# Loading the first attention's unit 0, and making its first pass and maxima, during the last rounds of the front stage

## The diff under test

Two units' query and key tiles, one tile of values and the tile of partial maxima are allocated outside of both stages. The front stage gets new steps. From round 34 on, SyncE issues 20 loads, two a round: the main rows, remaining rows and values of unit 0 and the main rows of unit 1. In rounds 45 to 57 there are 44 first products, each with its reduction: 32 of unit 0 and 12 of unit 1. They use the two PSUM banks that held the contexts. In round 54 unit 0's maxima are turned. The four rows of maxima are written by SyncE after its last round. To make room, several small tiles of the front stage move into `bias_raw`, and `val` moves into `qkv_raw`. The attention stage then begins with unit 0's second pass. Its SyncE loads unit 2 first, then the values, then units 3 and 4. The second attention (f2) is as before.

```diff
+ROWS, MAXIMA = (0, 64), 2 * DH
...
+def first_units(nc, tag, ctx):
+
+    def sb(name, shape, dt=F32):
+        return ctx.enter_context(nc.sbuf_tensor(f"{tag}_{name}", shape, dt, side="right"))
+
+    return {"qs": [sb(f"ready_qs{i}", [P, 2, T], BF16) for i in range(2)],
+            "ks": [sb(f"ready_ks{i}", [P, 2, T], BF16) for i in range(2)],
+            "va": sb("ready_va", [P, T // P, 2, 32]), "pm": sb("ready_pm", [P, 2, T // P, 2])}
+
+
+def main_rows(q, k, qk_d, u, query_tokens):
+
+    for h in range(2):
+        of_q, of_k = qk_d[0, 2 * u + h, :, :, 0:query_tokens], qk_d[1, 2 * u + h]
+        yield k[ROWS[h]:ROWS[h] + 64, 0], of_k[0:2].rearrange("(o b) d t -> o (b d) t", o=1).broadcast_to([2, 2 * DH, T])
+        for part in range(2):
+            yield (q[ROWS[h] + 32 * part:ROWS[h] + 32 * part + 32, 0],
+                   of_q[part:part + 1].broadcast_to([2, DH, query_tokens]))
+
+
+def rest_rows(q, k, qk_d, u, query_tokens):
+
+    for h in range(2):
+        of_q, of_k = qk_d[0, 2 * u + h, :, :, 0:query_tokens], qk_d[1, 2 * u + h]
+        yield q[ROWS[h]:ROWS[h] + 32, 1], of_q[0:3:2]
+        for r, part in enumerate((2, 0)):
+            yield k[ROWS[h] + r * DH:ROWS[h] + (r + 1) * DH, 1], of_k[part]
...
+
+    QT, SIDES, AHEAD = T // P, 4 * (T // P), 12
+    FETCH, FETCHES = 34, 20
+    sides_in = {45: 2, 46: 2, 47: 3, 48: 3, 49: 4, 50: 4, 51: 4, 52: 5, 53: 5, 54: 3, 55: 3, 56: 3, 57: 3}
+    TURNED_AT = SIDES + 3
+    assert sum(sides_in.values()) == SIDES + AHEAD
+
+    def sides(r):
+
+        start = sum(n for at, n in sides_in.items() if at < r)
+        return range(start, start + sides_in.get(r, 0))
 
...
+        steps += [("fetch", i) for i in range(2 * (r - FETCH), 2 * (r - FETCH) + 2) if 0 <= i < FETCHES]
+        steps += [("side", j) for j in sides(r)[:2]]
...
+        steps += [("reduce", j) for j in sides(r)[:2]]
+        steps += [("side", j) for j in sides(r)[2:4]]
...
+        steps += [("reduce", j) for j in sides(r)[2:4]]
+        steps += [("side", j) for j in sides(r)[4:]]
...
+        steps += [("reduce", j) for j in sides(r)[4:]]
+        steps += [("largest", 0)] * (SIDES - 1 in sides(r))
+        steps += [("maxima", 0)] * (TURNED_AT - 1 in sides(r))
...
@@ -287,9 +368,34 @@
                     wait_read(sp, ("val", n))
                     sp.dma_start(group_view(v_d, n // 2), val[:, :, :]).then_inc(val_out, 16)
 
+            def fetch(i):
+                if i == 0:
+                    for s in parts_out:
+                        sp.wait_ge(s, PER * 96)
+                    sp.wait_ge(val_out, PER * 16)
+                    sp.wait_ge(ready_set, 2)
+                n, m = divmod(i, 6)
+                if n < 3:
+                    at = n // 2
+                    rows = rest_rows if n == 1 else main_rows
+                    dst, a = list(rows(ready["qs"][at], ready["ks"][at], qk_d, at, T))[m]
+                    sp.dma_start(dst, a).then_inc(rest_in if n == 1 else side_in[at], 16)
+                else:
+                    sp.dma_start(ready["va"][:, :, m, 0:DH], v_d[0:T, m * DH:(m + 1) * DH].rearrange("(k p) d -> p k d", p=P)
+                                 ).then_inc(va_in, 16)
+
+            def store_maxima(_):
+                sp.wait_ge(side_neg, 1)
+                for dst, a in maxima_rows(ready["qs"][0], sneg, QT):
+                    sp.dma_start(dst, a).then_inc(side_rows, 16)
+
             go({"project": lambda t: store_group(t // K4) if t % K4 == K4 - 1 else None, "norm2": store_source,
                 "rotate": lambda m: store_parts(m, ((0, hi_ready),)),
-                "split": lambda m: store_parts(m, ((1, mid_ready), (2, lo_ready))), "values": store_values})
+                "split": lambda m: store_parts(m, ((1, mid_ready), (2, lo_ready))), "values": store_values, "fetch": fetch})
+            store_maxima(0)
+            sp.wait_ge(rest_in, 6 * 16)
+            sp.wait_ge(va_in, 2 * 16)
+            sp.wait_ge(side_rows, 4 * 16)
             sp.wait_ge(src_out, NG * 16)
             sp.wait_ge(val_out, NG * 16)
             for s in parts_out:
...
+            nc.gpsimd.memset(ready["va"][:, :, :, :], 0.0).then_inc(ready_set, 1)
+            pool.wait_ge(ready_set, 1)
+            nc.gpsimd.memset(ready["va"][:, :, :, DH:DH + 1], 1.0).then_inc(ready_set, 1)
+            for n, rows in enumerate(rows_of_ones(ready["ks"][0]) + rows_of_ones(ready["ks"][1])):
+                pool.wait_ge(ready_set, 2 + n)
+                nc.gpsimd.memset(rows, 1.0).then_inc(ready_set, 1)
+            pool.wait_ge(ready_set, 6)
...
+            def reduce(j):
+                n = j % SIDES
+                dve.wait_ge(side_made, side_place(j) + 1)
+                nc.vector.tensor_reduce(ready["pm"][:, n % 2, n // 4, n // 2 % 2:n // 2 % 2 + 1], side_bank(side_place(j))[:, :], AX.X,
+                                        ALU.max).then_inc(side_read, 1)
+
+            def largest(_):
+                dve.wait_ge(side_read, SIDES)
+                of_heads = smx[:, :].rearrange("p (h q) -> p h q", h=2)
+                nc.vector.tensor_reduce(of_heads, ready["pm"][:, :, :, :], AX.X, ALU.max, negate=True).then_inc(side_largest, 1)
+                nc.vector.tensor_copy(identb[:, :], ident[:, :]).then_inc(identb_ready, 1)
+                dve.wait_ge(side_largest, 1)
+                nc.vector.tensor_copy(spair[:, :, 0], of_heads).then_inc(side_parts, 1)
+                dve.wait_ge(side_parts, 1)
+                nc.vector.tensor_tensor(spair[:, :, 1], of_heads, spair[:, :, 0], ALU.subtract).then_inc(side_parts, 1)
+
...
+            def side_free(n):
+
+                if n - 2 == TURNED_AT:
+                    pe.wait_ge(side_neg, 1)
+                elif n >= 2:
+                    pe.wait_ge(side_read, n - 1 - (n - 2 > TURNED_AT))
+
+            def side(j):
+                u, n = divmod(j, SIDES)
+                p, half, h = n // 4, n // 2 % 2, n % 2
+                if j == 0:
+
+                    pe.wait_ge(ctx_ready, NG // PER * 4)
+                if n == 0:
+                    pe.wait_ge(side_in[u], 6 * 16)
+                side_free(side_place(j))
+                rows = slice(ROWS[h], ROWS[h] + 4 * DH)
+                nc.tensor.matmul(side_bank(side_place(j))[:, :], ready["qs"][u][rows, 0, p * P:(p + 1) * P],
+                                 ready["ks"][u][rows, 0, half * G:(half + 1) * G], start=True, stop=True).then_inc(side_made, 1)
+
+            def maxima(_):
+                pe.wait_ge(side_parts, 2)
+                pe.wait_ge(identb_ready, 1)
+                side_free(TURNED_AT)
+                nc.tensor.transpose(side_bank(TURNED_AT)[0:4 * QT, 0:P // 2].bitcast(BF16),
+                                    spair[:, :, :, :].rearrange("p h s q -> p (h s q)"), identb[:, :]).then_inc(side_made, 1)
...
-    ROWS, MAXIMA = (0, 64), 2 * DH
+    U0, MAINS = (1, 2) if ready else (0, 0)
...
-        before = [("first", 0, j) for j in range(FIRSTS)] + [("maxima", 0)] + [("first", 1, j) for j in range(LEAD * PER_STEP)]
+        before = [] if ready else ([("first", 0, j) for j in range(FIRSTS)] + [("maxima", 0)]
+                                   + [("first", 1, j) for j in range(LEAD * PER_STEP)])
...
-            load(0)
+            load(MAINS)
             for b in range(NV):
                 load_values(b)
-            for u in range(1, 3):
+            for u in range(MAINS + 1, 3):
                 load(u)
-            max_rows(0)
+            if not ready:
+                max_rows(0)
             for u in range(3, NB):
...
+                    pool.dma_start(dst, a).then_inc(rest_in[u % NB], 16)
+
+            if not ready:
+                load_rest(0)
+                values(0)
+                pool.wait_ge(va_ready, 1)
+                set_rows(1)
             load_rest(1)
+            if ready:
+                set_rows(2)
             load_piece(0)
             load_piece(1)
             values(1)
             for i in range(2, NB):
-                pool.wait_ge(va_ready, i)
-                set_rows(i)
+                pool.wait_ge(va_ready, i - U0)
+                if i > MAINS or not ready:
+                    set_rows(i)
                 load_rest(i)
                 values(i)
 
...
-            negatives(0)
+            if not ready:
+                negatives(0)
...
+            if not ready:
+                for j in range(FIRSTS):
+                    reduce_first(("first", 0, j))
+                largest(0)
+                split_maxima(dve, nc.vector, 0)
             dve.wait_ge(ident_in, 16)
             nc.vector.tensor_copy(identb[:, :], ident[:, :]).then_inc(identb_ready, 1)
-            for j in range(LEAD * PER_STEP):
-                reduce_first(("first", 1, j))
+            if not ready:
+                for j in range(LEAD * PER_STEP):
+                    reduce_first(("first", 1, j))
             for u in range(units):
...
```

(89 more changed lines are left out.)

39 lines of the change are left out of this document (24 added, 15 removed).

## What the kernel has to compute

```python
x = L0_attn_a_x                                  # (4, 1024, 256)
x = x + attn_a(layernorm(x))                     # linear attention: softmax on q and k over 16 features
x = x + ffn(layernorm(x))                        # softmax attention over 16 heads of 16, then experts
x = x + attn_b(layernorm(x))                     # attention across the 4 batches, with relative positions
x = x + ffn(layernorm(x))

# the first part of ffn, which the change touches
q = apply_rope((src @ Wq)...); k = apply_rope((src @ Wk_c @ Wk)...); v = (src @ Wv_c @ Wv)...
attn = softmax(einsum('bhqd,bhkd->bhqk', q, k) / sqrt(16))
sa = einsum('bhqk,bhkd->bhqd', attn, v)
```

## Baseline

| what | before |
|---|---|
| time, median of 3 runs | 2315.35 us (2312.06 to 2316.86) |
| profiled execution | 2313.44 us, span 2311.7 us on its slowest core |
| TensorE matmul busy | 1953.2 us (84%) |
| VectorE busy | 1532.1 us (66%) |
| ScalarE busy | 1019.0 us (44%) |
| GpSimd busy | 817.1 us (35%) |
| spans of the eight cores | 2297.0 to 2311.7 us, granted clock 0.908 to 0.915 |

### Its profile

How to read it: one execution, slowest core, us unless ns; L and a number is a source line. 1 busy time by engine, 2 the same in 40 slices (tenths; PEclk the granted TensorE clock), 3 DMA queues, 4 the chain that set the end, 5 groups by cost and what they waited for, 6 DMA issues and landing times. The chain is left out here.

```text
span 2311.7 us, 33920 instructions; the slowest of 8 cores (2297.0 to 2311.7 us)
## 1 busy us (share of the span) xinstructions
PE 1953.2 (84%) x12162; PEld 1216.6 (53%) x12162; DVE 1532.1 (66%) x3214; ACT 1019.0 (44%) x1526; POOL 817.1 (35%) x952
## 2 busy tenths in 40 slices
PE   5899838999999999996738999999759998537868
PEld 5788712333233233223627888898657777412256
DVE  5897638999999999991753544454347776436533
ACT  3454524778777777774522212222132221106720
POOL 3356864233222122100451424243354441255310
PEclk9999956999999999997868999999879999658979
DMA  4024552222211111104431100100040000233110
GB/s 123 1 65 123 171 138 86 61 69 74 70 42 56 53 42 56 34 2 120 154 127 46 38 26 28 35 24 26 15 140 21 18 18 12 87 115 99 51 45 9
DMA packets 116731, 145.62 MB, mean 63 GB/s; under 512 B 22516, under 2 KB 91380, under 8 KB 115926
## 3 DMA queue, kind: packets, MB, share of 16 engines
q1 hardware_dynamic: 92982, 106.66, 15.0%
q0 software_dynamic: 23584, 36.80, 5.5%
HBM read 94.02 MB, written 49.03 MB: 62 GB/s over the span
## 5 line engine op out<-in xcount | busy, mean ns | idle before, releaser
L1249 DVE TENSOR_REDUCE f_fa_pm<-f_fa_ring 128x1 f32<-128x512 f32 x1152 | 718.3, 684 | 83.7 <-PE f_fa_ring L1318 79.0
L1208 ACT ACTIVATE f_fa_probs<-f_fa_score 128x1024 f32<-128x1024 f32 x576 | 561.9, 1022 | 215.9 <-PE f_fa_score L1343 213.1
L1318 PE MATMUL f_fa_ring<-f_fa_ks,f_fa_qs 64*128 64x512 bf16 x1152 | 304.6, 401 | 66.1 <-DMA f_fa_qs<-ffn_qk 55.5
L1343 PE MATMUL f_fa_score<-f_fa_qs,f_fa_ks 64*128 64x512 bf16 (+1 forms) x2304 | 319.0, 383 | 28.9 <-issue 15.1
L1357 PE MATMUL f_fa_acc<-f_fa_probs,f_fa_va 128*32 128x512 f32 (+1 forms) x2560 | 316.8, 567 | 2.2 <-ACT f_fa_probs L1208 1.1
L1318 PEld LDWEIGHTS f_fa_ring<-f_fa_ks,f_fa_qs 64*128 64x128 bf16 x1152 | 85.1, 94 | 389.4 <-DVE f_fa_pm L1249 260.6
L1343 PEld LDWEIGHTS f_fa_score<-f_fa_qs,f_fa_ks 64*128 64x128 bf16 (+1 forms) x2304 | 112.8, 96 | 141.9 <-issue 39.8
L1896 POOL TENSOR_TENSOR fe_hl<-fe_v,fe_hh 128x384 fp32r<-128x384 f32 x88 | 88.8, 1016 | 102.5 <-ACT fe_hh L1935 102.3
L1977 DVE SCALAR_TENSOR_TENSOR fe_acc<-fe_ex,fe_row,fe_acc 128x256 f32<-128x256 f32 x132 | 63.9, 484 | 87.1 <-PE fe_ex L2052 84.0
L1149 POOL COPY f_fa_va<-f_fa_values 128x256 f32<-128x256 f32 x40 | 15.8, 395 | 298.6 <-PE f_fa_acc L1357 273.7
L2742 POOL TENSOR_TENSOR ra_prod<-ra_q 128x1024 f32<-128x1024 f32 x32 | 72.6, 2270 | 101.9 <-ACT ra_q L2783 101.3
(11 more groups left out here) (450 smaller groups left out, 4441.8 us busy)
## 6 DMA issues: line engine op xcount, KB each, us to landing
ffn_qk<-fr_parts SPq DMA_DIRECT2D x96, 128.0 KB, 2.3
f_fa_ks<-ffn_qk SPq DMA_DIRECT2D x80, 128.0 KB
f_fa_raw<-w POOLq DMA_DIRECT2D x20, 512.0 KB, 6.1
fe_row<-sorted_rows SPq DMA_DIRECT2D x11, 780.0 KB, 4.4
f_fa_qs<-ffn_qk SPq DMA_DIRECT2D x128, 64.0 KB
f_fa_ks<-ffn_qk POOLq DMA_DIRECT2D x160, 32.0 KB, 3.1
f_fa_values<-ffn_values SPq DMA_DIRECT2D x5, 1024.0 KB, 12.2
fr_x<-x SPq DMA_DIRECT2D x8, 512.0 KB, 9.6
```

The source lines that it names most:

```text
L1208: nc.scalar.activation(probs[n % 4][:, :, :], score[n % 2][:, :, :], ACT.Exp, scale=SCALE).then_inc(exp_done, 1)
L1249: nc.vector.tensor_reduce(pm[:, j % 2, j // 4, j // 2 % 2:j // 2 % 2 + 1], bank(x)[:, :], AX.X, ALU.max).then_inc(ring_read, 1)
L1318: nc.tensor.matmul(bank(x)[:, :], qs[u % NB][rows, 0, p * P:(p + 1) * P], ks[u % NB][rows, 0, half * G:(half + 1) * G], start=True, stop=T ...
L1343: mm = nc.tensor.matmul(score[n % 2][:, h], ks[u % NB][rows, part, k * P:(k + 1) * P], qs[u % NB][rows, part, queries], start=part == 0, s ...
```

## Forecast, written ahead of the run

Bounds: full GpSimd in the front's last rounds, and the attention prelude's path of loads, first pass, maxima and products, with GpSimd's prelude the next limit. 30 - 4 - 3 - 3 = 20 us gives 2295 us, range 2284 to 2308.

## Timing with the edit

Change in run time: +0.56%.

The changed kernel takes 2330.06 us (median of 7 runs, lowest 2322.01), the kernel before 2313.94 us (median of 7, lowest 2312.06). The ratio is 1.0056, with a 95% interval of 1.0031 to 1.0082. It is slower by about 13 us, where 20 us less was forecast.

A forecast was written before the change was run, and what follows sets the result against it.

The forecast's parts named there:

- nearly fill [VectorE's] idle time: Front's last rounds: the 44 reductions, 0.6 us each, are 26 us on VectorE and nearly fill its idle time.
- 4 us for a later front: Front: GpSimd's feeding products wait behind some reductions and 20 loads share SyncE's queue with the stores; estimated cost 4 us.
- The way to the other side: Front: 13 rounds stretch by 2 us or more, fetches delay stores, over 30 us later, about 2320 us; slower: chance 0.04.
- The fetches it also blamed: SyncE's queue in the front: the 20 early loads delay the stores, part of the front ending over 30 us later.
- The gain at attention's start: Attention's prelude: unit 1's maxima split moves from 389.3 to 359 us, a gain of 30 us.
- its limit: Attention's prelude: GpSimd splits unit 1's maxima only after filling and loading units 1 to 4; TensorE waits at step 5.
- The rows of maxima behind the last store: End of the front: four rows of maxima are issued after its last store, costing 3.27 us, 3 in the sum.
- The slower steps after the split: Attention, after unit 1's split: TensorE idles before it, then steps run at a lower clock, estimated cost 3 us.

## Afterwards

### Why the prediction was wrong

**The main cause.** On core 1, the 44 early products and their reductions make the front stage end 28.3 us later, and this eats the 26.3 us that the shorter start of attention gives. Nearly all of it belongs to the reductions and the waits for them: with the early loads alone the front ended 0.8 us earlier than before the change and the kernel took 2289.18 us; with the products but without their reductions it ended 3.2 us later (2295.42 us); with both it ends 28.3 us later, and the median time is 2330.06 us, against 2313.94 before.

**The step that failed** is the sentence that the reductions "nearly fill [VectorE's] idle time", with an estimate of 4 us for a later front. It measured 28.3 us. Two things were wrong in it. VectorE's idle time, about half of the last rounds, was not free: TensorE's products, VectorE's multiplication and GpSimd's rotation form one chain through every round, each engine goes through its work in program order, and a reduction put ahead of a multiplication delays GpSimd once GpSimd has caught up. GpSimd, full before, waited for VectorE for 4.29, 9.31 and 12.94 us ahead of the last three of its steps that read VectorE's multiplications. And a third side product in a round has to wait for a reduction, since only two banks are there, with the front's own products behind it on TensorE: TensorE stood idle for 20.5 us in such waits. The same 44 products and reductions, never three in a round and begun nine rounds earlier, cut these waits to 4.1 us, ended the front 10.3 us sooner and made the kernel 0.48% faster than before the change (2308.05 us). Spread with three in rounds 38 to 41 they ended it 7.9 us later than the change does. So it counts where the work stands. But the third product is not all of the cost: without any, the front still ended 18.0 us later than before the change. TensorE waited 4.2 us there for the early loads and 4.7 us for ScalarE's copy of the turned maxima, and how the rest divides between the reductions' own time, the waits and the lower clock is not shown.

**The way to the other side was the real one.** The prediction named it, rounds that stretch by 2 us or more each until the front ends 30 us later, and gave a slower kernel a chance of 0.04. The attention stage's first instruction did slip by 30.6 us. The stretch grew with the number of side products: none in rounds 45 and 46, which have two each, 4.2 us in rounds 47 and 48 together, 12.9 in rounds 53 and 54. The fetches it also blamed had no part in the changed kernel: the loads alone cost nothing that shows.

**The gain at attention's start was sized nearly right, and its limit half seen.** The forecast was that unit 1's maxima would be split 30 us sooner after the stage's start, held by GpSimd's filling and loading of buffers. Measured on core 1, the distance from GpSimd's first instruction to the split fell from 68.5 to 42.3 us, a gain of 26.3. Most of what is missing is that the tile of values arrived 23.0 us after GpSimd's first instruction, where it was 20.6 before. That GpSimd alone was the limit is not so. With GpSimd's rows and loads moved ahead of the values, the split came 11.0 us sooner and unit 2's maxima 3.9 us later than without the move. SyncE was still issuing the loads of unit 4 when unit 1's maxima were ready, so their rows were issued at 391.7 us, against 392.1 without the move. Two queues end at about the same time there.

**The small terms held.** The rows of maxima behind the last store were put at 3 us and cost 2.3. The slower steps after the split, at a lower clock, were put at 3 us. From the split of unit 1's maxima to the copy of unit 2's it took 2.2 us more than before (26.0 against 23.8), with TensorE idle and its granted clock at 0.50 from 380 to 390 us. The sum on core 1 is 28.3 + 2.3 - 26.3 + 2.2 = 6.5 us: unit 2's maxima are copied at 416.9 us instead of 410.4, the last unit's 6.9 us later, and the core's span is 8.3 us longer.

**What stays open.** The ratio of 1.0056 is 13 us (7 to 19 by its interval), more than the 4.5 to 9.6 us by which the attention stage ended later on the six cores whose clock was not lowered in it. On core 0 the span grew by 11.8 us and the attention stage ended 4.5 us later; on core 1 it was 8.3 and 6.9. The rest arises in later stages, whose code the change leaves alone, and no experiment isolated it. Part of it may be the difference between executions.

### What to carry to other kernels

An engine that is idle half of the time in a stage is not free if each round's chain runs through it: before filling its gaps, follow the chain and put the new work where no engine later in the chain waits for what stands behind it. With two buffers between two engines, two items a round can be nearly free (16 of them, in rounds 43 to 50, cost nothing in one arrangement and 2 us in another), while more make the two engines take turns. When such work is moved to earlier rounds, see that its inputs are there: here its first item then waited 4 to 5 us for its loads. When work moves from a stage's start to the stage before, look for the second and third queue that ends at the same time, for they bound what can be won.

### What the runs showed of the hardware

TensorE's granted clock fell where its work had gaps, in both kernels. The windows are of core 1, the first two before the change, the last two after it:

```profile
290.00:300.00 10.00, 6.41 (x20) 5.26 (x21) 3.36 (x6) 4.68 (x9) 9.76 (x9) 0.53 0.57 171
300.00:310.00 10.00, 4.82 (x31) 3.98 (x29) 3.08 (x5) 4.07 (x7) 9.42 (x8) 0.98 0.43 125
```

```profile
290.00:300.00 10.00, 7.53 (x38) 5.05 (x37) 5.65 (x10) 4.35 (x8) 5.71 (x6) 1.00 0.45 131
310.00:320.00 10.00, 6.95 (x25) 3.78 (x24) 4.77 (x9) 2.13 (x4) 4.07 (x4) 0.67 0.04 13
```

Before the change it was 0.53 in one window, after TensorE had been idle for 6.55 us, and back at 0.98 in the next. After it, it was 0.56, 0.67, 0.50 and 0.50 in the four windows from 300 to 340 us. A projection product took 0.63 us at 1.2 GHz where it took 0.39 us at 2.4 GHz, in both kernels. So the low clock adds to a slow chain, but how much of the 28.3 us it is, no run shows. The Trainium skill, "TensorE: Matmul & The Clock Gate", section "A second HAM failure mode: psum-queue depth-cycling", says that small idle gaps between groups of matmuls that cycle through PSUM banks can make the clock fall and rise again. The granted clock of 0.63, 1.00, 0.56 and 0.67 in the windows from 280 to 320 us after the change agrees with it, though the gaps here are of some us, the clock also fell without side products, and no run held the gaps and the work apart.

In the profiled execution of the changed kernel two cores of one die had a clock between the two levels, 0.81 from 50 to 250 us, while the other two of that die had 0.90 to 1.00 in the same 50 us windows. The windows are of core 4 and core 7:

```profile
100.00:150.00 50.00, 48.48 (x310) 43.31 (x309) 47.36 (x135) 23.19 (x47) 21.00 (x30) 1.00 0.13 43
```

```profile
100.00:150.00 50.00, 50.00 (x280) 45.59 (x279) 44.01 (x125) 23.15 (x46) 19.33 (x27) 0.81 0.12 37
```

Core 7 ended its front with the last subtraction at 356.5 us where core 1 had it at 341.6. The clock was low from 50 us on, long before any side product, so these are not what lowered it. On the other die, cores 2 and 3 had 0.81 from 1750 to 1900 us of the same execution, while cores 0 and 1 had 0.97 to 1.00. The same page, section "Seeing it yourself", states a limiter that takes a whole die to 13/16 of the clock when three of its cores run dense matmuls. The value agrees, 0.81; the extent doesn't, as here two cores of four had it, on either die.
